# Expert tiles of 128 tokens, tokens stationary and weights moving, with the down product issued one tile later

### Which function is being tuned?

```python
scores = jax.nn.softmax(x @ gate_w.T, axis=-1)
topk_w, topk_i = jax.lax.top_k(scores, TOP_K)          # TOP_K = 2
g = jnp.einsum('nh,ehi->eni', x, w_gate)
u = jnp.einsum('nh,ehi->eni', x, w_up)
h = jax.nn.silu(g) * u
eo = jnp.einsum('eni,eih->enh', h, w_down)
combine = jnp.zeros((N, E)).at[jnp.arange(N)[:, None], topk_i].add(topk_w)
y = jnp.einsum('ne,enh->nh', combine, eo) + shared_experts(x)
```

### Which lines change?

Lists are padded to tiles of 128 rows, with at least three tiles to an expert. The gate and up products hold a block of 128 turned tokens stationary and move 352 columns of the weights, 24 matmuls a tile. The gated rows then stand with the tokens on the partitions, and `turn_hidden` turns them on TensorE by three transposes into `psH`. The down product of a tile (`down_before`) is issued after the gate and up products of the next tile, and the next rows are turned in the middle of the gate and up products. GpSimd copies gathered rows into `xs_row`, and no longer takes part in the splitting of weights, which ScalarE and VectorE do in pieces behind the first two tiles of an expert. Cut to its core:

```diff
+    FEWEST = 3
+    MIN_TILES = TOP * N // P
+    MAX_TILES = MIN_TILES + FEWEST * E
...
+                    then_read(v.tensor_scalar(tiles_of[:, :], tiles_of[:, :], -ROUND, float(FEWEST), ALU.add, ALU.max))
...
+            xsT = [sb(f"xsT_{p}", [P, KH, P], F32R) for p in ("hi", "lo")]
+            gate = sb("gate", [P, I])
+            hid = sb("hid", [P, I])
+            hidT = [sb(f"hidT_{p}", [P, KI, P], F32R) for p in ("hi", "lo")]
+            eo = sb("eo", [P, H])
+            xs_row = sb("xs_row", [P, H])
...
+            psT = stage.enter_context(nc.psum_tensor("psT", [P, 2, 512], F32))
+            psG = stage.enter_context(nc.psum_tensor("psG", [P, 2, 512], F32))
+            psH = stage.enter_context(nc.psum_tensor("psH", [P, 2, 512], F32))
+            psO = stage.enter_context(nc.psum_tensor("psO", [P, 512], F32))
+            KX = KH // 2
...
+            HALF_GU = GU // 2
+            SHARES = (((every, slice(0, HALF_GU)), (every, slice(HALF_GU, GU))),
+                      ((every, slice(GU, FULL_COLS)), WE_PIECES[1]))
+            PIECES = sum(len(share) for share in SHARES)
+
+            H_PARTS = ((every, slice(0, 2)), (slice(0, REST), slice(2, 3)))
...
+                def ready(n, h):
+                    pool.wait_ge(xsT_full, n)
+                    pool.wait_ge(xs_loaded[h], (n - h) * (16 // HALVES) + 16)
+                    g.tensor_tensor(tick[:, 1:2], tick[:, 1:2], tick[:, 1:2], ALU.add).then_inc(tick_made, 1)
+                    g.tensor_copy(xs_row[:, :], xs[:, h, :]).then_inc(xs_ready, 1)
+                def fetch(n, h):
+                    pool.wait_ge(xs_ready, n - 1)
+                    fetch_rows(pool, n, h)
+                pool.wait_ge(xs_loaded[0], 16)
+                g.tensor_copy(xs_row[:, :], xs[:, 0, :]).then_inc(xs_ready, 1)
+                fetch(2, 0)
+                with pool.Fori(0, n_half) as two:
                     for h in range(HALVES):
+                        n = two * HALVES + (1 + h)
+                        ready(n, 1 - h)
+                        fetch(n + HALVES, 1 - h)
...
+                def turn(n):
+                    pe.wait_ge(xs_ready, n + 1)
+                    if not is_now(n, 0):
+                        pe.wait_ge(xsT_lo, n * 2)
                     for k in range(KH):
-                        ins = t.transpose(psT[:, h, k * P:(k + 1) * P], xs[:, h, k * P:(k + 1) * P], ident[:, :])
+                        ins = t.transpose(psT[:, k // KX, k % KX * P:(k % KX + 1) * P], xs_row[:, k * P:(k + 1) * P],
+                                          ident[:, :])
                     ins.then_inc(xsT_full, 1)
-                def gate_up(pair, slot, j):
-
-                    rows = k_rows(j)
-                    pe.wait_ge(hid_done, pair * KI + j + 1)
-                    for g in range(2):
-                        m = 0
-                        for k in range(KH):
-                            c0 = (2 * k + g) * I + j * P
-                            for a, c in PARTS:
-                                ins = t.matmul(psG[0:rows, j, g, 0:PAIR], we[slot][a][:, c0:c0 + rows],
-                                               xsT[c][:, k, :], start=(m == 0), stop=(m == 3 * KH - 1))
-                                m += 1
+                def gate_up(n, slot):
+                    pe.wait_ge(hid_done, n + 1)
+                    m = 0
+                    for k in range(KH):
+                        if k % KX == 0:
+                            pe.wait_ge(xsT_lo, n * 2 + k // KX + 1)
+                        for a, c in PARTS:
+                            for g in range(2):
+                                c0 = (2 * k + g) * I
+                                ins = t.matmul(psG[:, g, 0:I], xsT[a][:, k, :], we[slot][c][:, c0:c0 + I],
+                                               start=(m == 0), stop=(m == 3 * KH - 1))
+                            m += 1
+                        if k == KX - 1:
+                            turn(n + 1)
                     ins.then_inc(gu_full, 1)
-                def down(pair, slot, h):
-                    pe.wait_ge(eo_done, pair * HALVES + h + 1)
+                def turn_hidden(n):
+                    pe.wait_ge(hid_done, n + 2)
+                    for k in range(KI):
+                        rows = k_rows(k)
+                        ins = t.transpose(psH[0:rows, k // 2, k % 2 * P:(k % 2 + 1) * P], hid[:, k * P:k * P + rows],
+                                          ident[:, :])
+                    ins.then_inc(hT_full, 1)
+                def down_before(n, slot):
+                    pe.wait_ge(eo_done, n)
                     m = 0
                     for k in range(KI):
                         rows = k_rows(k)
-                        if h == 0:
-                            pe.wait_ge(hid_lo, pair * KI + k + 1 + KI)
+                        if k % 2 == 0:
+                            pe.wait_ge(hid_lo, n * 2 + k // 2)
                         for a, c in PARTS:
-                            ins = t.matmul(psO[:, h, :], hidT[a][0:rows, k, h * P:(h + 1) * P],
-                                           we[slot][c][0:rows, GU + k * H:GU + (k + 1) * H],
+                            ins = t.matmul(psO[:, :], hidT[a][0:rows, k, :], we[slot][c][0:rows, GU + k * H:GU + (k + 1) * H],
                                            start=(m == 0), stop=(m == 3 * KI - 1))
                             m += 1
                     ins.then_inc(eo_full, 1)
-                def tile_pair(pair, slot):
-                    pe.wait_ge(xsT_lo, pair * HALVES + 4)
-                    for j in range(KI):
-                        gate_up(pair, slot, j)
-                    for h in range(HALVES):
-                        turn(pair + 1, h)
-                    for h in range(HALVES):
-                        down(pair, slot, h)
-
-                for h in range(HALVES):
-                    turn(0, h)
-
-                def each(expert, slot):
-                    pe.wait_ge(const_made, 6)
-                    pe.wait_ge(we_lo, expert + 1)
-                    pe.wait_ge(we_lo_pool, expert + 1)
-
-                experts(pe, each, tile_pair)
+                def one(expert, slot):
+                    first, end = bounds(pe, expert)
+                    if not is_now(expert, 0):
+                        pe.wait_ge(we_lo, expert * PIECES)
+                    gate_up(first, slot)
+                    if not is_now(expert, 0):
+                        down_before(first, 1 - slot)
+                    turn_hidden(first)
+                    with pe.Fori(first + 1, end) as n:
+                        gate_up(n, slot)
+                        down_before(n, slot)
+                        turn_hidden(n)
+                    if is_last(expert):
+                        down_before(end, slot)
+                pe.wait_ge(const_made, 6)
+                turn(0)
+                experts(pe, one)
...
+                def split(expert, slot, i):
+                    if i == 0:
+                        act.wait_ge(we_loaded, expert * 64 + 64)
+                    for rows, cols in SHARES[i]:
+                        s.activation(we[1 - slot][0][rows, cols], we_raw[rows, cols], ACT.Copy).then_inc(we_hi, 1)
...
+                def turned(n):
+                    act.wait_ge(xsT_full, n + 1)
+                    for q in range(2):
+                        s.activation(xsT[0][:, q * KX:(q + 1) * KX, :],
+                                     psT[:, q, 0:KX * P].rearrange("p (k n) -> p k n", n=P),
+                                     ACT.Copy).then_inc(xsT_hi, 1)
+                def silu(n):
+                    act.wait_ge(gu_full, n + 1)
+                    s.activation(gate[:, :], psG[:, 0, 0:I], ACT.Silu).then_inc(gate_done, 1)
+                def hidden(n):
+                    act.wait_ge(hT_full, n + 1)
+                    for part, ks in H_PARTS:
+                        s.activation(hidT[0][part, ks, :], in_psH(part, ks), ACT.Copy).then_inc(hid_hi, 1)
+                def output_before(n):
+                    if not is_now(n, 0):
+                        act.wait_ge(eo_full, n)
+                        act.wait_ge(eo_stored, n * 16)
+                        s.activation(eo[:, :], psO[:, :], ACT.Copy).then_inc(eo_done, 1)
+                def tile(n):
+                    silu(n)
+                    turned(n + 1)
+                    output_before(n)
+                    hidden(n)
+                def one(expert, slot):
+                    first, end = bounds(act, expert)
+                    for i in range(2):
+                        tile(first + i)
+                        if not is_last(expert):
+                            split(expert, slot, i)
+                    prepare_out(expert)
+                    with act.Fori(first + 2, end) as n:
+                        tile(n)
+                    if is_last(expert):
+                        output_before(end)
+                turned(0)
+                experts(act, one)
```

(181 more changed lines are left out.)

80 lines of the change are left out of this document (35 added, 45 removed).

### Where does the old version spend its time?

One profiled execution on the slowest core, in us unless ns is written; L12 is line 12 of the kernel. 1 busy time (PEld: TensorE's weight loads), 2 busy tenths in 40 slices (PEclk: granted clock), 3 DMA queues, 4 the chain that ended last, 5 costly groups with the idle time before them and its releaser, 6 DMA issues. The chain is left out here.

```text
span 1901.3 us, 30350 instructions
## 1 busy us (share of the span) xinstructions
PE 1815.4 (95%) x10198; PEld 1507.0 (79%) x10199; DVE 1041.5 (55%) x1756; ACT 810.4 (43%) x1524; POOL 577.7 (30%) x579
## 2 busy tenths in 40 slices
PE   4999999999999998999999998989999999998999
PEld 3877777777778786777777777989888988896887
DVE  5777777777776868843333333243333233325776
ACT  3656564747565666322222333333333333332332
POOL 1243443425161526300000201232333233327442
PEclk9999999999999999999999998999999999998999
DMA  7130303030302023514222223532333233327996
GB/s 223 67 129 4 132 9 123 11 121 14 118 22 110 33 99 136 200 56 167 102 109 110 99 70 124 185 107 72 112 120 109 83 117 128 112 71 257 350 339 220
DMA packets 99540, 226.82 MB, mean 119 GB/s; under 512 B 18865, under 2 KB 33201, under 8 KB 95409
## 3 DMA queue, kind: packets, MB, share of 16 engines
q1 hardware_dynamic: 79520, 189.04, 27.5%
q0 software_dynamic: 11360, 37.23, 6.3%
q10 hardware_dynamic: 8624, 0.10, 0.2%
HBM read 144.54 MB, written 81.79 MB: 119 GB/s over the span
## 5 line engine op out<-in xcount | busy, mean ns | idle before, releaser
L1571 PE MATMUL psG<-xsT_hi,we_hi 128*128 128x256 f32 (+1 forms) x888 | 250.6, 282 | 1.5 <-DVE xsT_lo L1691 1.5
L1571 PE MATMUL psG<-xsT_hi,we_lo 128*128 128x256 f32 (+1 forms) x888 | 250.7, 282 | 0.0
L1571 PE MATMUL psG<-xsT_lo,we_hi 128*128 128x256 f32 (+1 forms) x888 | 249.8, 281 | 0.0
L456 PE MATMUL psD<-xnT_hi,w_in_hi 128*128 128x512 f32 x576 | 227.2, 394 | 0.0
L456 PE MATMUL psD<-xnT_lo,w_in_hi 128*128 128x512 f32 x576 | 225.3, 391 | 0.0
L456 PE MATMUL psD<-xnT_hi,w_in_lo 128*128 128x512 f32 x576 | 225.3, 391 | 0.0
L372 POOL TENSOR_TENSOR seg_rhs_hi<-upto,dA_hi 128x1024 fp32r<-128x1024 f32 x64 | 135.9, 2145 | 242.9 <-DVE dA_lo L811 242.9
L1698 DVE TENSOR_TENSOR hid<-psG,gate 128x256 f32<-128x256 f32 (+1 forms) x111 | 46.2, 421 | 293.7 <-ACT gate L1637 293.7
L767 DVE SCALAR_TENSOR_TENSOR acc<-psD,cw,acc 128x511 f32<-128x511 f32 (+2 forms) x240 | 168.5, 744 | 28.9 <-ACT acc L624 25.3
L1571 PEld LDWEIGHTS psG<-xsT_hi,we_hi 128*128 128x128 f32 (+1 forms) x888 | 160.6, 181 | 3.6 <-issue 1.9
L1571 PEld LDWEIGHTS psG<-xsT_lo,we_hi 128*128 128x128 f32 (+1 forms) x888 | 160.7, 181 | 1.5
(11 more groups left out here) (241 smaller groups left out, 4276.6 us busy)
## 6 DMA issues: line engine op xcount, KB each, us to landing
expert_rows<-eo SPq DMA_DIRECT2D x74, 256.0 KB, 2.5
mixer_y<-ybuf SPq DMA_DIRECT2D x32, 512.0 KB, 2.6
s_y_in<-mixer_y SPq DMA_DIRECT2D x32, 512.0 KB, 3.3
y_raw<-mixer_y SPq DMA_DIRECT2D x32, 512.0 KB, 6.3
xrow<-_attn_hidden_states_dram SPq DMA_DIRECT2D x9, 1024.0 KB, 6.5
xn_rows<-xrow SPq DMA_DIRECT2D x8, 1024.0 KB, 4.8
xn_turned<-xnT_hi SPq DMA_DIRECT2D x8, 1024.0 KB, 8.4
xn_turned<-xnT_lo SPq DMA_DIRECT2D x8, 1024.0 KB, 10.3
```

What stands on the lines that cost most here:

```text
L456: ins = t.matmul(dst, w[s][:, k, j * P:(j + 1) * P], xnT[m][:, k, :], start=(n == 0), stop=(n == 3 * KH - 1))
L1571: ins = t.matmul(psG[0:rows, j, g, 0:PAIR], we[slot][a][:, c0:c0 + rows], xsT[c][:, k, :], start=(m == 0), stop=(m == 3 * KH - 1))
```

### How long did it take before?

| | before |
|---|---|
| time, median of three runs | 1901.79 us |
| profiled execution's own time, and its span | 1903.16 us, 1901.3 us |
| granted TensorE clock, mean | 0.985 |
| TensorE busy | 1815.4 us (95%), 10198 matmuls |
| VectorE, ScalarE, GpSimd busy | 1041.5, 810.4, 577.7 us |
| stores of expert rows | 74, 256 KB each |

### What was predicted before the run?

TensorE, going from matmul to matmul without a gap, was taken to bound the expert stage. 530 - 462 - 10 gave 58 us less, stated as 52 us with an allowance: 1850 us, range 1832 to 1874 us.

### Did it help?

Run time went down by 3.1%.

The kernel takes 1843.76 us, the median of four runs (1841.6 to 1844.66), against 1902.22 us of the kernel before, timed again beside it. The ratio is 0.9688, with a 95% interval of 0.9674 to 0.9703: 58.5 us less. The forecast was 1850 us, in a range from 1832 to 1874 us.

What follows compares the result with a forecast made beforehand.

Steps and rivals of the forecast that it cites:

- The forecast's sum: Expert stage: 64 full tiles and half a tile for each of eight experts, about 68 tiles instead of 74, 462 us.
- hardly less than half a pair: One new tile on TensorE: 3.9 us gate and up, 0.8 us transposes, 2.1 us down matmuls, 6.8 us in all.
- Its pair: A pair of tiles before the change: 72 x 0.12 + 0.91 + 4.21 = 13.8 us on TensorE, 37 of them 509 us.
- The step from 256 columns at 0.12 us and 512 at 0.234 us to 0.163 us for 352 columns: Gate and up products: a matmul of 352 columns should stand 0.163 us from the next, 24 taking 3.9 us a tile.
- The wait at changes of expert: Down product waiting for split hidden rows at seven changes of expert, 21 us before the change; it goes.
- 10 us for new delays: Changes of expert: splits that VectorE takes over from GpSimd may delay a product there; 10 us left for this.
- 2.1 us of down matmuls hide activation and product: Steady tile: the late down product gives ScalarE and VectorE 2.1 us for activation and product, so TensorE should not wait.
- The forecast's way to a slower kernel: Activation, product, transposes and next split don't fit behind nine down matmuls; TensorE waits 1.1 us in 68 tiles, 75 us: 1920 us.
- The forecast's terms: Expert stage: 530 us before (pairs 509, waits 21), 462 us of tiles after, 10 us for delays; 58 us less.
- for a tile more and some waits: Allowance for one tile more than thought and some waits, which took the stated gain from 58 to 52 us.

### Why was the prediction right?

**The main cause is padding.** The kernel went from 1902.2 to 1843.8 us, 58.5 us less, and 34.0 us of this is that TensorE, which has hardly a gap in the expert stage, does 69 tiles of 128 rows instead of 37 pairs, which are 74 tiles. With the lists padded to pairs again, and all else as after the change, the kernel took 1877.7 us with 74 tiles: 34.0 us for five tiles, 6.8 us each, and the trace has 6.73 us from tile to tile. The forecast's sum had about 68 tiles; with 69, one tile was missing from it.

**A tile costs what half a pair cost.** The forecast put a tile of the new form at 6.8 us, "hardly less than half a pair" (13.8/2 = 6.9 us by its sum). Measured are 6.73 us, and 6.77 us for half a steady pair. Its pair was a little too dear: the 0.91 us for eight transposes run from the start of the product before them, whose 0.12 us are then counted twice. The step from 256 columns at 0.12 us and 512 at 0.234 us to 0.163 us for 352 columns held: after the change four such matmuls begin in 0.65 us, 0.163 us each. The new form of the products therefore saves next to nothing in a steady tile: 24 wider matmuls gain about what three transposes of the hidden rows cost.

**But it is what makes the finer tile possible.** With weights stationary and 128 tokens moving, the kernel took 2069.6 us. Such a matmul starts 0.112 us after the one before with 128 stationary columns and 0.085 us with 96, against 0.12 us with 256 columns moving. The ratio 0.112/0.085 = 1.32 is that of the stationary columns, 128/96 = 1.33: with so few columns moving, the pace of these matmuls goes by the stationary block. The page "TensorE: Matmul & The Clock Gate" of the Trainium skill, section "LDWEIGHTS (loading the stationary operand)", gives columns/1.2 ns for a load; as an estimate that is 107 and 80 ns, and the trace of these matmuls agrees within 6%. The transposes do not: with 128 stationary columns too, they start 0.088 us apart (four in 0.35 us).

**The wait at changes of expert.** In the kernel before, the down product waited 21 us in all for the split hidden rows, at the seven changes of expert. The forecast took this wait as gone, and left 10 us for new delays. The expert stage runs from the first transposes to the first matmul of the output product; less its tiles at their steady pace, 38.7 us of it were left before and 15.5 us after, 23 us less. This is most of what the padding does not explain. Two things belong to the wait that the forecast did not see. First its origin: GpSimd split expert weights while VectorE prepared output weights, and the latter took 4.14 us a piece. With the preparation moved behind the first pair of tiles in the kernel before, it took 0.75 us, and the kernel 1886.7 us, against 1904.1 us without the move, timed beside it. After the change GpSimd splits no weights in the stage, and the trace shows 0.74 us in the median. Second, its price: behind five of the seven waits the down matmuls ran in part at the lower level of the TensorE clock (1.2 GHz) and took 1.4 to 2.3 us longer, 8 us in all. At one of these changes the granted clock was 0.69 from 1335 to 1340 us, with down matmuls 0.43 us apart instead of 0.23 us. So 21 us of waits cost some 30 us; with 11 us of waits less, the kernel before was 17 us faster.

The page "SBUF — State Buffer" of the Trainium skill, section "SBUF: two separate sides", says that a VectorE instruction with two SBUF inputs and a GpSimd one that reads SBUF exclude each other for a whole instruction. The trace agrees: GpSimd's first piece, 4.3 us long (the mean of its kind) from 1328.07, ends at 1332.4, and VectorE's preparation, begun at 1328.78, ends at 1332.92, 0.5 us later, where alone it takes 0.75 us. What the kernel would take with GpSimd's split alone taken away was not measured, nor which of the parts of the change (this split, the pieces behind the tiles, the late down product) it took to remove the wait.

**The delays that replaced it.** The 10 us left for them is of the right size but not of the kind named: no split of weights on VectorE made TensorE wait at a change of expert; 4.4 us are TensorE's own issue, 0.6 us at each of seven changes, and 3.3 us are three single waits in the first and the last tile.

**The late down product.** The forecast said that a steady tile does not wait because 2.1 us of down matmuls hide activation and product. In the trace the hidden row is ready 0.85 us before it is due. With the down product put back into its own tile the kernel took 2075.6 us, 232 us more: 150.3 us are waits, 2.2 us in each tile, and 65 us are down matmuls behind those waits at the lower level of the TensorE clock (granted 0.52 in one such stretch, 0.42 us apart). The forecast's way to a slower kernel, 1.1 us of waits in each tile, did not come about; without the late issue the waits are twice that, and the clock comes on top.

**The sum.** The forecast's terms gave 530 - 462 - 10 = 58 us, and the number stated was 52 us, for a tile more and some waits. Measured are 58.5 us. The stage was put at 530 us before and 472 us after; the traces have 539.7 and 479.8 us. Before, the steady pairs were put at 509 us and measure 501 us, and what is not steady was put at 21 us, the wait alone, and measures 38.7 us: the clock behind the waits and the ends of the stage were left out. After, a tile and the ends were missing. With the 69 tiles that ran, the terms give 51 us. So the mechanism was right, and that the terms come out at 58 us is partly luck: the missing tile and the missing price of the waits cancel.

### What carries over to other kernels?

Where an engine without gaps works in padded blocks, count the blocks: a finer block is worth the blocks that it removes (here five of 74), if its products can be arranged so that enough columns move for each stationary block. Such a block shortens the time in which another engine's chain must fit, so give the chain cover by issuing the dependent product one block later. When a wait seems to come from a long instruction, look at what another engine does beside it before moving work: the same instruction can be five times shorter elsewhere.

### What did the runs show of the hardware?

- A gate or up matmul with 128 columns moving starts 0.112 us after the last, one with 256 columns 0.12 us: half the columns save 7% with 128 stationary columns. With 96 stationary columns it is 0.085 us against 0.12 us.
- Waits of TensorE cost more than their length. With two waits in each tile, of 1.1 to 1.5 us and of 1.0 us, the nine down matmuls behind them took 3.5 to 3.7 us in 40 of 69 tiles and 2.1 to 2.2 us in 28; waits of 1.11 and 1.02 us stand ahead of both kinds. In one of the 40 they stood 0.42 us apart for some 3 us, with a granted clock of 0.52 (near the level of 1.2 GHz); in one of the 28 they stood 0.23 us apart, with a clock of 1.00.
- The preparation of output weights on VectorE took 4.14 us beside GpSimd's split of expert weights and 0.75 us without it; the split of hidden rows took 3.46 us and 0.41 us. Two products of `psG` and `gate` beside such a split took 0.76 us, as elsewhere.
